# One accumulator bank for each of the experts' four products, with shared down products ordered among the expert steps

### What is the reference?

```python
x = x + 0.5 * ffn(layernorm(x))
x = x + attn(layernorm(x))
x = x + 0.5 * ffn(layernorm(x))

# ffn: 64 experts, 4 chosen for each token, at most 32 tokens (CAP) for each expert
logits = flat @ router_w.T
scores = softmax(logits)
_, topk_idx = top_k(logits + router_bias, 4)
...
xg = flat[tok_table]
g = einsum('ecd,efd->ecf', xg, gate_w)          # F = 64
u = einsum('ecd,efd->ecf', xg, up_w)
y = einsum('ecf,edf->ecd', silu(g) * u, down_w)
out = zeros_like(flat).at[tok_table.reshape(-1)].add((y * w_table[..., None]).reshape(-1, d))
sg = einsum('nd,sfd->nsf', flat, sh_gate_w)     # shared experts, 512 hidden in all
su = einsum('nd,sfd->nsf', flat, sh_up_w)
out = out + einsum('nsf,sdf->nd', silu(sg) * su, sh_down_w)
```

### Which lines change?

The four products of an expert step get one bank each: the turned rows in gate1, the gate and up products in rl0, the turned hidden values in up1, the down products in rl1. The gate and up products of one step therefore wait for VectorE's read of the step before (`ehid_done`, G instead of G - 1). The down product writes 256 columns in each of four matmuls, instead of 128 columns in each of eight, and the down weights are laid out for it on the host. Banks tb0 and tb1 are no longer used by the experts, so `down(1)` and `down(5)` stand among the expert steps. More of the shared `gate_up` pieces (8 to 14 of a phase, before 8 to 10) use only the first bank of their pair. The first phase's two norm products move to another bank. The written-out order of the calls changes on every engine, in both phases and at both ends of attention; the number of steps stays.

```diff
@@ -40,7 +40,7 @@
 SCALE = 1.0 / float(np.sqrt(np.float32(HD)))
 RAWS, XGS, YS, ZS = 7, 10, 7, 4
 ZPIECES = (4, 16)
-AMID = (8, 9, 10)
+AMID = (8, 9, 10, 11, 12, 13, 14)
 RANK = 16384.0
 LOW, LOWER = -3.0e38, -3.2e38
 PBITS = 15
@@ -230,11 +230,7 @@
         b_s0, b_s1, b_s2, b_v, b_o, b_out, b_p0, b_p1 = m.banks(("b_s0", "b_s1", "b_s2", "b_v", "b_o", "b_out", "b_p0",
                                                                  "b_p1"))
         gate, up, tb, rl, b_s, b_p = ((gate0, gate1), (up0, up1), (tb0, tb1), (rl0, rl1), (b_s0, b_s1, b_s2), (b_p0, b_p1))
-        b_x, b_h, b_act = gate1[:, 0:D], up1[:, 0:P], (tb0[:, 0:P], tb1[:, 0:P])
-        with ExitStack() as below:
-            for n in range(6):
-                below.enter_context(nc.psum_tensor(f"below{n}", [P, 512], F32))
-            b_y = below.enter_context(nc.psum_tensor("b_y", [P, 2, 512], F32))
+        b_x, b_h, b_act, b_y = gate1[:, 0:D], up1[:, 0:P], rl0[:, 0:P], rl1[:, 0:D]
         ctx.enter_context(nc.psum_tensor("all_banks", [P, 8 * 512], F32))
 
         names = ("consts p_hi p_lo veps_ready rstd_ready nmr_ready xn_ready xt_turned hi_done lo_done "
@@ -262,7 +258,7 @@
 
         block = ctx.enter_context(nc.Block())
 
-        CONSTS, PACE = 12, 5
+        CONSTS, PACE, QK_AT = 12, 5, 9
         shared = ((raw_r, [rw[:, :, k * E:(k + 1) * E] for k in range(2)], "in_r"), (raw_g, [t[:] for t in gw], "in_g"),
                   (raw_u, [t[:] for t in uw], "in_u"), (raw_d, [t[:] for t in dw], "in_d"))
 
@@ -293,9 +289,9 @@
             part = raw[G % RAWS][:, k * 2 * EG * F:(k + 1) * 2 * EG * F]
             return part.rearrange("p (w e f) -> p w e f", w=2, e=EG)[:, :, e, :]
 
-        def down_of(G, k, e):
-
-            return raw[G % RAWS][k * F:(k + 1) * F, 4 * D + e * P:4 * D + (e + 1) * P]
+        def down_of(G, e):
+
+            return raw[G % RAWS][e % 2 * F:(e % 2 + 1) * F, 4 * D + e // 2 * D:4 * D + (e // 2 + 1) * D]
 
         def bank_of(n):
 
@@ -394,8 +390,6 @@
                     pe.wait_ge(q["ax_added"], 2 * U)
                 else:
                     pe.wait_ge(q["x_added"], 2 * c)
-                if c % NCH == 1:
-                    pe.wait_ge(q["ehid_done"], NG * (lap + 1))
                 for t, mi in ([(t, mi) for mi in range(SM) for t in range(4)] if final else [(t, mi) for t in range(4) for mi in range(SM)]):
                     if final and t == 0:
                         if mi == 2:
@@ -449,12 +443,15 @@
                 s = G % 2
                 pe.wait_ge(raw_in[G % RAWS], 16 * (G // RAWS + 1))
                 pe.wait_ge(q["sb_x"], G + 1)
-                pe.wait_ge(q["x_added"], 2 * (NCH * (G // NG) + 1))
-                if G >= 2:
-                    pe.wait_ge(q["ehid_done"], G - 1)
+                if G % NG == 0:
+                    pe.wait_ge(q["idx_ready"], G // NG + 1)
+                if G > 0:
+                    pe.wait_ge(q["ehid_done"], G)
+                if G == QK_AT:
+                    pe.wait_ge(q["qk_ready"], 1)
                 for k in range(DC):
                     for e in range(EG):
-                        ins = pe.matmul(b_act[s][e * CAP:(e + 1) * CAP, :], xgT[s][:, k, e * CAP:(e + 1) * CAP],
+                        ins = pe.matmul(b_act[e * CAP:(e + 1) * CAP, :], xgT[s][:, k, e * CAP:(e + 1) * CAP],
                                         gate_up_of(G, k, e), start=(k == 0), stop=(k == DC - 1))
                 ins.then_inc(q["act_done"], 1)
 
@@ -466,14 +463,12 @@
             def expert_out(G):
                 s = G % 2
                 pe.wait_ge(q["sb_h"], G + 1)
+                if G % NG == 0:
+                    pe.wait_ge(q["idx_ready"], G // NG + 1)
                 pe.wait_ge(q["y_sb"], G)
-                if G == 12:
-                    pe.wait_ge(q["qk_ready"], 1)
-                for k in range(DC):
-                    for e in range(EG):
-                        ins = pe.matmul(b_y[e * CAP:(e + 1) * CAP, k, 0:P],
-                                        ehT[s][k * F:(k + 1) * F, e * CAP:(e + 1) * CAP], down_of(G, k, e),
-                                        start=True, stop=True)
+                for e in range(EG):
+                    ins = pe.matmul(b_y[e * CAP:(e + 1) * CAP, :], ehT[s][e % 2 * F:(e % 2 + 1) * F, e * CAP:(e + 1) * CAP],
+                                    down_of(G, e), start=True, stop=True)
                 ins.then_inc(q["y_done"], 1)
 
             def project(bank, n, u):
@@ -504,7 +499,7 @@
             def norm_qk(p):
                 pe.wait_ge(q["qk_squared"], p + 1)
                 if p == 0:
-                    pe.wait_ge(q["y_sb"], 12)
+                    pe.wait_ge(q["ehid_done"], QK_AT)
                     pe.wait_ge(q["consts"], CONSTS + 1)
                 else:
                     pe.wait_ge(q["v_sum"], 2 * B * (p - 1) + 3)
@@ -513,10 +508,10 @@
             def norm(p):
                 pe.wait_ge(q["squared"], p + 1)
                 if p == 0:
-                    pe.wait_ge(q["y_sb"], NG)
+                    pe.wait_ge(q["ehid_done"], NG)
                 else:
                     pe.wait_ge(q["v_sum"], 2 * B * (p - 1) + 7)
-                pe.matmul((b_v[:, 0:2] if p else b_p1[:, D:D + 2]), ones[:], norms[:], start=True, stop=True).then_inc(q["normed"], 1)
+                pe.matmul((b_v[:, 0:2] if p else b_p0[:, D:D + 2]), ones[:], norms[:], start=True, stop=True).then_inc(q["normed"], 1)
 
             def values(n):
                 if n < 2 * B:
...
@@ -604,89 +599,89 @@
             gate_up(6)
             table(0)
             gate_up(7)
+            gate_up(8)
             turn_expert(0)
+            expert_in(0)
             turn_expert(1)
-            expert_in(0)
+            turn_expert(2)
             expert_in(1)
-            gate_up(8)
-            turn_expert(2)
+            turn_expert(3)
             expert_hidden(0)
-            turn_expert(3)
-            expert_out(0)
             expert_in(2)
             turn_expert(4)
+            expert_out(0)
             expert_hidden(1)
+            turn_expert(5)
             expert_in(3)
-            turn_expert(5)
             expert_hidden(2)
             expert_out(1)
+            turn_expert(6)
+            expert_in(4)
             expert_hidden(3)
-            expert_in(4)
+            expert_out(2)
+            turn_expert(7)
             expert_in(5)
-            expert_out(2)
+            gate_up(9)
+            expert_in(6)
             expert_hidden(4)
             expert_out(3)
-            turn_expert(6)
-            expert_in(6)
-            turn_expert(7)
             turn_expert(8)
+            expert_in(7)
             expert_hidden(5)
-            expert_in(7)
-            turn_expert(9)
+            expert_out(4)
             expert_hidden(6)
-            expert_out(4)
-            gate_up(9)
-            expert_hidden(7)
+            down(1)
             expert_out(5)
             expert_in(8)
+            gate_up(10)
+            norm_qk(0)
+            turn_expert(9)
             expert_out(6)
+            expert_hidden(7)
             expert_in(9)
             turn_expert(10)
+            expert_hidden(8)
             expert_out(7)
+            expert_in(10)
+            expert_hidden(9)
             turn_expert(11)
-            expert_in(10)
+            expert_out(8)
+            expert_in(11)
+            expert_hidden(10)
             turn_expert(12)
-            expert_hidden(8)
-            expert_hidden(9)
-            expert_out(8)
-            expert_hidden(10)
-            expert_in(11)
+            expert_out(9)
             expert_in(12)
-            expert_out(9)
             turn_expert(13)
             expert_hidden(11)
             expert_out(10)
+            expert_in(13)
             turn_expert(14)
             expert_hidden(12)
-            expert_in(13)
             expert_out(11)
+            expert_in(14)
+            expert_hidden(13)
             turn_expert(15)
-            expert_in(14)
-            norm_qk(0)
-            gate_up(10)
-            expert_hidden(13)
             expert_out(12)
             expert_in(15)
+            expert_hidden(14)
             expert_out(13)
-            expert_hidden(14)
+            expert_hidden(15)
             expert_out(14)
-            expert_hidden(15)
             expert_out(15)
-            down(1)
             gate_up(11)
+            norm(0)
             gate_up(12)
-            norm(0)
             gate_up(13)
...
@@ -1096,7 +1091,7 @@
                 act.wait_ge(q["act_done"], G + 1)
                 if G >= 2:
                     act.wait_ge(q["ehid_done"], G - 1)
-                act.activation(esil[G % 2][:], b_act[G % 2][:, 0:F], ACT.Silu).then_inc(q["esil_done"], 1)
+                act.activation(esil[G % 2][:], b_act[:, 0:F], ACT.Silu).then_inc(q["esil_done"], 1)
 
             def expert_hidden(G):
                 act.wait_ge(q["h_turned"], G + 1)
@@ -1109,8 +1104,7 @@
                 act.wait_ge(q["ws_ready"], G + 1)
```

(283 more changed lines are left out.)

798 lines of the change are left out of this document (384 added, 414 removed).

### What did one profiled run look like?

How to read it: one execution, slowest core, us unless ns; L and a number is a source line. 1 busy time by engine, 2 the same in 40 slices (tenths; PEclk the granted TensorE clock), 3 DMA queues, 4 the chain that set the end, 5 groups by cost and what they waited for, 6 DMA issues and landing times.

```text
span 1000.3 us, 18953 instructions
## 1 busy us (share of the span) xinstructions
PE 929.0 (93%) x6026; PEld 592.0 (59%) x6028; DVE 719.0 (72%) x2006; ACT 645.5 (65%) x1410; POOL 639.2 (64%) x599
## 2 busy tenths in 40 slices
PE   4987878999999999999999999999999999977787
PEld 3764665566556556565565565565565556764476
DVE  7853288987787777778777777777777789873265
ACT  5625225988767777777777777777777878434321
POOL 2357567898666768868766866876676566147522
PEclk9999798999999999999999999999999999998799
DMA  9959354667655768986885975766665647447683
GB/s 336 401 170 329 138 193 170 132 135 129 137 102 126 158 144 184 176 183 136 189 192 87 151 146 96 145 105 137 101 143 85 127 85 120 139 165 265 225 306 131
DMA packets 302978, 165.60 MB, mean 166 GB/s; under 512 B 278176, under 2 KB 285600, under 8 KB 300832
## 3 DMA queue, kind: packets, MB, share of 16 engines
q1 hardware_dynamic: 297696, 146.56, 62.8%
q0 software_dynamic: 3072, 9.44, 2.7%
q10 hardware_dynamic: 2112, 8.39, 2.1%
HBM read 68.93 MB, written 28.31 MB: 97 GB/s over the span
## 4 chain that ended last, share of the span: by engine, by line
PE 76%; DVE 11%; issue 4%; POOL 3%; DMA 3%; ACT 2%; another core or an unknown queue 0%; DVEq 0%; ACTq 0%; POOLq 0%; SPq 0%
PE b_p L109 5%; PE b_o L109 5%; PE b_o L110 5%; PE b_o L111 5%; PE b_p L110 5%; PE b_p L111 5%; PE b_s L109 5%; PE b_s L110 5%; PE b_s L111 5%; PE b_out L109 3%; PE b_out L110 3%; PE b_out L111 3%; PE b_v L109 3%; PE b_v L111 3%; PE b_v L110 3%
## 5 line engine op out<-in xcount | busy, mean ns | idle before, releaser
L2429 POOL TENSOR_TENSOR h<-pr,h 128x512 f16<-128x512 f32 x256 | 293.2, 1157 | 181.6 <-ACT h L1157 176.0
L1147 ACT ACTIVATE pr<-b_s,nmax,kappa 128x512 f32<-128x512 f32 x256 | 197.4, 773 | 29.8 <-DVE nmax L1886 28.2
L1883 DVE TENSOR_SCALAR_CACHE_REDUCE junk<-b_s 128x512 bf16<-128x512 f32 x256 | 175.3, 685 | 35.3 <-PE b_s L111 34.2
L1157 ACT ACTIVATE h<-pr 128x512 f16<-128x512 f32 x256 | 154.0, 626 | 2.2 <-DMA pT<-h 2.2
L1910 DVE SCALAR_TENSOR_TENSOR x<-b_out,rinv,x 128x256 f32<-128x256 f32 x256 | 110.4, 472 | 47.0 <-PE b_out L111 46.9
L109 PE MATMUL b_p<-xh,w 128*128 128x512 f16 x256 | 98.6, 385 | 1.5 <-DVE xh L1687 1.5
L109 PE MATMUL b_s<-kT,qT 128*128 128x512 f16 x256 | 97.6, 381 | 1.1 <-ACT pr L1147 1.1
L110 PE MATMUL b_p<-xh,w 128*128 128x512 f16 x256 | 98.0, 383 | 0.0
L111 PE MATMUL b_p<-xh,w 128*128 128x512 f16 x256 | 98.0, 383 | 0.0
L109 PE MATMUL b_o<-pT,v 128*128 128x512 f16 x256 | 97.2, 380 | 0.0
L110 PE MATMUL b_o<-pT,v 128*128 128x512 f16 x256 | 97.0, 379 | 0.0
(11 more groups left out here) (212 smaller groups left out, 2279.9 us busy)
## 6 DMA issues: line engine op xcount, KB each, us to landing
raw<-in_experts SPq DMA_DIRECT2D x32, 768.0 KB, 7.0
raw_cs<-in_heads SPq DMA_DIRECT2D x16, 1024.0 KB, 5.6
zrows<-zero ACTq DMA_DIRECT2D x4, 2048.0 KB, 16.9
z<-zrows SPq DMA_DIRECT2D x16, 512.0 KB, 3.9
zrows<-zero SPq DMA_DIRECT2D x16, 512.0 KB, 3.0
zl<-zrows SPq DMA_DIRECT2D x16, 512.0 KB, 11.2
rows<-xn SPq DMA_DIRECT2D x8, 512.0 KB, 12.4
pT<-h SPq DMA_TRANSPOSE x256, 3.3
```

The source lines that it names most:

```text
L1147: act.activation(pr[n % 4][:], b_s[n % 3][:], ACT.Exp, bias=nmax[:, u % 2, i:i + 1], scale=kappa[:, s:s + 1], accum_out=rsum[:, u % 2, i:i ...
L1157: act.activation(h[n % 4][:, 0, :], pr[n % 4][:], ACT.Copy).then_inc(q["p_high"], 1)
L1883: dve.tensor_scalar(junk[n % 2][:], b_s[n % 3][:], 0.0, None, ALU.add, ALU.max, accum_out=peaks[:, n % 2:n % 2 + 1]).then_inc(q["peak_read ...
L2429: pool.tensor_tensor(h[n % 4][:, 1, :], pr[n % 4][:], h[n % 4][:, 0, :], ALU.subtract).then_inc(q["p_split"], 1)
```

### How fast was the old version?

| what | value |
|---|---|
| time, median of 3 (lowest to highest) | 1000.83 us (1000.62 to 1002.66) |
| the profiled execution's own time, and its span | 1002.27 us, 1000.3 us |
| mean granted TensorE clock | 0.976 |
| TensorE matmul busy | 929.0 us, 93% of the span |
| VectorE, ScalarE, GpSimd busy | 719.0, 645.5, 639.2 us |
| share of the chain that ended last that is TensorE's | 76% |

### What was expected?

TensorE, busy for 93% of the span, was taken as the limit, with gains only in the expert phases: -10 (idle time) - 2 (clock) + 6 (down products) + 1 (single bank) = -5 us, giving 996 us, range 987 to 1004.

### What happened to the run time?

Change in run time: +0.42%.

The kernel became slower, not faster: 1006.33 us in the median of 21 runs (1000.74 to 1011.33), against 1001.47 us for the kernel before on the same chips. The ratio is 1.0042, with a 95% interval of 1.0025 to 1.0058. The profiled execution took 1006.97 us, its span is 1005.1 us.

What follows compares the result with a forecast made beforehand.

Steps and rivals of the forecast that it cites:

- Idle time refilled, 10 us: Expert steps of both phases: a shared down chunk fills half of TensorE's 21.3 us idle time, saving 10 us.
- Clock, 2 us: TensorE in the expert windows: denser work holds the granted clock better, counted as a gain of 2 us in all.
- The chunk's size, 13.6 us: Shared down chunk put into each phase's expert steps: 48 matmuls of 283 ns, about 13.6 us of filler.
- Longer down products, 6 us: Expert down products: 0.64 us instead of 0.45, adding 0.19 us a step, 6 us over 32 steps if none is hidden.
- The single bank, 1 us: Expert gate and up products: each waits for VectorE's last read, 1.3 us within a 2.5 us step, charged 1 us.
- The way to the other side, 1006 us: Last expert step: chunk delays it 13.6 us, sums come late with less cover; 1006 us; slower by over 0.2%: chance 0.22.

### Why was the prediction wrong?

**The main cause of the outcome.** The kernel took 1006.33 us where 996 us had been predicted, in a range of 987 to 1004. It became 0.42% slower than before because one call stands too late in VectorE's new order. The addition of the second phase's third shared chunk was ready when TensorE had finished that chunk, at 962.5 us. It stood behind three calls that waited for pieces not yet made and behind four sums of scattered rows, and began at 982.71 us. The last chunk's matmuls needed those banks: TensorE waited 6.85 us for them and ran its next 24 matmuls in 5.5 us, at a granted clock of 0.50. With this one call moved up in front of two of the three calls and of the four sums, and nothing else changed, the kernel took 1000.44 us, ratio to the kernel before 0.9983 (0.9961 to 1.0005), against 1.0042 with the call late. The loss is gone; a clear gain over the kernel before is not shown by that run. The same move in a kernel whose late shared pieces alternate between banks was worth 6.4 us on one chip (1006.27 to 999.85 us), and there the ratio to the kernel before is 0.9967 (0.9947 to 0.9987): that variant of the change is faster, by about 3 us.

**The step that failed.** The prediction took its sum from the expert windows alone: ten microseconds of idle time refilled, two of clock, six for longer products, one for the single bank, -5 us in all. It had no term for the stretch behind them, and none for the orders of the other engines, though the change rewrites all of them. Inside the expert windows of the second phase the gain came: from 900 to 950 us idle time fell from 11.5 to 4.8 us and the clock rose from 0.84 and 0.75 to 0.98 and 1.00. Behind them, from the last scatter to the end, the kernel went from 48.7 to 55.6 us, of which the late call accounts for 6.0 us in the traces.

**Idle time refilled, 10 us.** The windows themselves show 6.7 us less idle time in the second phase and 0.7 us less in the first (9.1 us between 75 and 125 us, where they had 9.8). But idle time filled at one place is not yet time saved. The chunk and the piece that fill the expert steps are missing from the stretch behind them: TensorE is idle there for 18.8 us where it was idle for 8.1, and still for 15.3 us with the late call moved up. That stretch then takes 49.6 us, no less than the 48.7 us of before, although it has less to do. So the idle time largely moved from the expert steps to the tail. These are single traces, and no run had the chunk back behind the expert steps with all else of the change kept.

**Clock, 2 us.** It rose in the second phase's two expert windows but fell elsewhere; over the span it went from 0.976 to 0.977, so this term is worth nothing that the profile shows.

**The chunk's size, 13.6 us.** This was wrong by more than twice. The prediction multiplied 48 matmuls by the 283 ns that a row gives for one. In the kernel before, the 48 matmuls of `down(5)` start 0.12 us apart and take from 950.47 to 956.32 us together, 5.9 us. 283 ns is how long one is under way, and they overlap. The Trainium skill warns of the same quantity (page "Perfetto Trace Analysis", section "Identifying the Most-Contended Engine"): matmul busy time is a poor measure of how close a kernel is to the engine's limit, because matmuls are pipelined. The page adds that they look smaller in a trace for it; in this trace one looks larger than its share of the time, 0.28 against 0.12 us, and the measurement decides. The page "TensorE: Matmul & The Clock Gate" of the Trainium skill, Part 1, gives a start-to-start time of the columns over the clock at 1.2 GHz, and of the same plus some 2.5 ns at 2.4 GHz. For 256 columns that is an estimate of 213 ns and 109 ns; the traces show 0.21 us at a granted clock of 0.50 and 0.12 us at full clock.

**Longer down products, 6 us.** They are longer, 0.64 us instead of 0.45, as the prediction said. But the kernel before with that form alone took 1001.02 us, ratio 0.9999 (0.9983 to 1.0015), so the term is zero within 2 us. Why is not settled: the product may lie beside waits that would have been there anyway, and in that run's trace the clock in the four expert windows is higher than before (1.00, 0.80, 0.93 and 0.86 instead of 0.96, 0.77, 0.84 and 0.75).

**The single bank, 1 us.** For the changed order the size fits: TensorE's waits for that bank come to 0.2 us in the first phase and 1.0 us in the second. The reasoning does not hold in general, and that the size fits is in part luck. The prediction compared 1.3 us, for a product and its release, with a step of 2.5 us or so (the second phase's scatters start 2.4 us apart on average, from 915.9 to 951.6 us). The mean hides that in the old order some of those products stand right behind each other, with nothing between them to cover the release. The kernel before with that bank alone took 1012.12 us against 1001.59, 10.5 us more, ten times the charge; TensorE waited 9.6 us for the release in eleven places, and the clock of two of the four expert windows fell, from 0.96 to 0.73 and from 0.75 to 0.64. With the second phase's old orders on the new banks, the kernel took 1005.02 us, ratio 1.0022 (0.9997 to 1.0046), even with the first phase as changed, and with the new orders, the late call moved and the same bank rule it took 999.85 us on the same chip. So the new order of the expert steps has first to pay for the bank that it took away. How the missing gain divides between this and the idle time that moved to the tail is not shown, since no run had the new orders with two banks.

**The way to the other side, 1006 us.** The prediction's case against itself was that the chunk delays the last expert step, and that the sums behind it come late with less work to cover them. It named the measured time, but by luck, since its mechanism holds only in part. The last expert step was not delayed, its scatter started 2.1 us earlier with the chunk done. That less work was left to cover the tail is true: a wait for GpSimd's half of the hidden values grew from 1.3 to 3.4 us, and to 6.7 us in two waits with the call moved. But with the call moved up and no filler given back, the loss was gone. That less filler made the late call visible is argued, not shown; it was not enough for the loss by itself.

**A rival that fell.** The rule that puts pieces 11 to 14 of a phase on one bank makes two of them wait 1.4 us each in the tail. Without it the kernel took 1006.27 us, ratio 1.0039 (1.0022 to 1.0056), the same as with it. The traces suggest that two effects cancel: without the rule the tail is 3.5 us shorter (52.1 instead of 55.6 us), but the way from the first phase's last scatter to attention's first output takes 78.9 to 80.2 us in three traces, where it takes 75.8 and 76.9 us with it.

Open: how much the first phase's change is worth alone. No run had the old first phase with the new second one, or the new first with all of the old second. The lead at the end of attention was 5.3 us, and 2.9 us in the kernel with the second phase's old orders, but single traced executions cannot place it more closely.

### What carries over to other kernels?

When an order is rewritten on several engines, look on each for calls whose data are ready and that stand behind one that waits: idle stretches of VectorE of 3.8 to 5.1 us ahead of a call showed it here, and moving one call was worth 5.9 us. Work moved into an idle stretch is missing where it came from: follow the idle time to the end of the span before counting it as won. A buffer taken away is priced by where its users stand next to each other in the order, not by the mean time of a step. A stretch of matmuls is priced by the distance of their starts, not by the duration of one.

### What did the runs show of the hardware?

- Four products of 64x32 weights and 256 columns (0.64 us) against eight of 128 columns on both halves of the rows (0.45 us): TensorE takes 0.19 us longer for the same result. The kernel before with the longer form alone took the same time (ratio 0.9999, 0.9983 to 1.0015).
- This wait cost more than itself. After 6.85 us without a matmul TensorE ran at a granted clock of 0.50 for 5.5 us, 0.21 us from start to start instead of 0.12. From the first start to the start of what follows, the 24 matmuls took 5.3 us (984.04 to 989.33 us), and the same 24 took 2.9 us (973.45 to 976.33 us) where the wait was gone: 2.4 us on top of the wait.
- One execution is a weak witness here. The changed kernel's 21 runs spread from 1000.74 to 1011.33 us, and the traced execution of the kernel with the call moved (997.44 us) lies 3.0 us below that kernel's median.
